# A graph-attention layer with residual and layernorm: the q projection by one level of Strassen's scheme over two groups at once

## The chip, the cores and the metric

The kernel runs on one core of one Trainium2 chip. The metric is the device time of one execution in microseconds (us). The engines in the profile are PE (matrix products, with PEld for its weight loads), DVE (vector), ACT (scalar), POOL (GpSimd) and SP (which here only issues DMAs).

## The reference

For each of 128 batches, x is 128 rows of 512 values and adj a 128x128 integer matrix:

```python
output = jnp.einsum('bni,io->bno', feature, weight)
q = jnp.einsum('bni,io->bno', feature, wq)
k = jnp.einsum('bni,io->bno', feature, wk)
alpha = jnp.einsum('bno,bmo->bnm', q, k)
alpha = jnp.maximum(alpha, 0.0) * (graph != 0).astype(alpha.dtype)
alpha = jax.nn.softmax(alpha, axis=1)
return jnp.einsum('bnm,bmo->bno', alpha, output)
...
x = _layernorm(x + _L0_gnn_ref(x, adj, L0_gnn_weight, L0_gnn_wq, L0_gnn_wk), axis=-1)
```

All inputs and the output are float32.

## The kernel before, in words

The batches are handled in 32 groups of 4 (PACK = 4); a batch inside a group is an element e. Since scores are x wq wk' x', the kernel forms M = wq wk' once (with D = 512 rows and columns), so that one projection q = x M and one product of q with x give the scores. To keep float32 precision every operand is split into a high part, rounded to the matrix engine's float32r format, and a low part, which is the remainder; every product is then three matmuls (hi·hi, hi·lo, lo·hi). ACT writes the high part as a copy (`x_hi`, `moving_hi`, `v_hi`, `probs_hi`), and DVE or POOL subtracts it from the full value to get the low part (`x_lo` on POOL, L400; `moving_lo`, `v_lo`, `probs_lo` on DVE, L443, L448, L467).

Per group, PE runs in this order, all written out by hand:

- `project(g, slot, o)` for the four 128-row chunks o of q (L268): 12 matmuls of 512 columns each, so 48 in a group. `attend(g-1, 3)`, the last product of the group before, stands after the first of the four.
- For each element: `right` (L293, 12 matmuls of 256 columns: the last quarter of V = x W, and the 128 columns of scores), `left` (L282, 12 matmuls of 384 columns: the rest of V), and `attend` of the element before (L304, 3 matmuls of 512 columns: probabilities times V). Element 0 has `left` first.

PSUM holds two banks for q (`q_psum`), two for the attention output (`out_psum`), and two pairs of banks for V and scores (`vs_psum`), used by even and odd elements. `right(e+2)` therefore waits for `v_lo_done` of element e, and `attend(e)` waits for `v_lo_done`, `probs_lo_done` of e and for the residual of element e-2.

DVE's program for an element from 2 on is: `mask_scores` (mask and relu of the scores, L455, and the row maximum, L458), `residual` of element e-2 (L475), `invert_sum`, `statistics` of e-2 (L480), `split_probs` (L467), `mean_variance`, `split_v` (L448), `normalise` of e-2 (L491, a subtract and multiply over 512 values). ACT runs `exponentials`, `split_probs`, `split_v`. POOL splits the next group's x while q is projected, and computes the inverse deviation (L405, L407). SP loads xT, rows and adj for one group in one DMA each and stores one group's output in one DMA. The groups run in a loop of two groups per turn on every engine (`steady_loop`), with the first three and the last two groups written out.

Of the kernel before, what the change touches and what calls it, by code (L numbers as in the profile page):

```python
# [13 lines left out]
PACK = 4  # L14
EPS = 1e-5
WARM_UP = 6


def graph_attention_layernorm(
# [8 lines left out]

# [5 lines left out]
    LEFT = 3 * P  # L46

    with ExitStack() as ctx:  # L48
        def sb(name, shape, dt):
            return ctx.enter_context(nc.sbuf_tensor(name, shape, dt))  # L50
# [6 lines left out]

        wqk_hi = sb("wqk_hi", [P, CH - 1, 2 * D], F32R)  # L60
        wqk_lo = sb("wqk_lo", [P, CH - 1, 2 * D], F32R)
        warm = sb("warm", [P, D], mybir.dt.bfloat16)
        w_raw = sb("w_raw", [P, CH, D], F32)
        m_hi = sb("m_hi", [P, CH, D], F32R)
        m_lo = sb("m_lo", [P, CH, D], F32R)
        moving_hi = sb("moving_hi", [P, CH, 8, P], F32R)
        moving_lo = sb("moving_lo", [P, CH, 8, P], F32R)

        xT_raw = sb("xT_raw", [P, CH, N], F32)
        x_hi = sb("x_hi", [P, 2, CH, N], F32R)  # L70
        x_lo = sb("x_lo", [P, 2, CH, N], F32R)

        v_hi = sb("v_hi", [P, PACK, D], F32R)
        v_lo = sb("v_lo", [P, PACK, D], F32R)

        adj = sb("adj", [P, 2, N], I32)
        mask = sb("mask", [P, N], F32)
        alpha = sb("alpha", [P, PACK, P], F32)
        neg_max = sb("neg_max", [P, PACK], F32)
        exps = sb("exps", [P, PACK, P], F32)  # L80
        exp_sum = sb("exp_sum", [P, PACK], F32)
        inv_sum = sb("inv_sum", [P, PACK], F32)
        probs_hi = sb("probs_hi", [P, PACK, P], F32R)
        probs_lo = sb("probs_lo", [P, PACK, P], F32R)

        x_rows = sb("x_rows", [P, 2, PACK, D], F32)
        y = sb("y", [P, 2, PACK, D], F32)
        wqk_raw = y[:, :, :, :].rearrange("p s (h e) d -> p (s h) (e d)", h=2)
        stats = sb("stats", [P, PACK, 6], F32)
        mean_var = sb("mean_var", [P, PACK, 2], F32)  # L90
        var_eps = sb("var_eps", [P, PACK], F32)
        eps = sb("eps", [P, 1], F32)
        minus_half = sb("minus_half", [P, 1], F32)
        rstd = sb("rstd", [P, PACK], F32)

        q_psum = psum("q_psum", [P, 2, N])
        out_psum = psum("out_psum", [P, 2, D])
        vs_psum = psum("vs_psum", [P, 2, 1024])  # L100
        V0, S0 = P, P + D

        wqk_loaded = [sem(f"wqk_loaded{c}") for c in range(CH)]
        w_loaded = sem("w_loaded")
        xT_loaded = sem("xT_loaded")
        adj_loaded = [sem(f"adj_loaded{s}") for s in range(2)]
        rows_loaded = [sem(f"rows_loaded{s}") for s in range(2)]
        y_stored = [sem(f"y_stored{s}") for s in range(2)]
# [4 lines left out]
        m_lo_done = sem("m_lo_done")  # L113
        w_hi_done = sem("w_hi_done")
        w_lo_done = sem("w_lo_done")
        x_hi_done = sem("x_hi_done")
        x_lo_done = sem("x_lo_done")
        q_summed = sem("q_summed")
        q_hi_done = sem("q_hi_done")
        q_lo_done = sem("q_lo_done")  # L120
        mask_done = sem("mask_done")

# [15 lines left out]
        rstd_done = sem("rstd_done")  # L138
        y_done = sem("y_done")
        constants_set = sem("constants_set")  # L140
        warm_set = sem("warm_set")
        last_stored = sem("last_stored")
# [4 lines left out]
        def reached(eng, semaphore, count):  # L147

            if isinstance(count, int) and count <= 0:
                return  # L150
            eng.wait_ge(semaphore, count)

        def steady_loop(engine_type, end):

            return nc.Fori(1, end, engines=(engine_type,), hint_back_edge=True)

        def over_groups(engine_type, phase):


            phase(0, -1, 1)  # L160
            phase(1, 0, 0)
            phase(2, 0, 1)
            with steady_loop(engine_type, GROUPS // 2 - 1) as p:
                phase(2 * p + 1, p, 0)
                phase(2 * p + 2, p, 1)
            last = GROUPS // 2 - 1
            phase(GROUPS - 1, last, 0)
            phase(GROUPS, last, 1)

        def is_first(g):  # L170
            return isinstance(g, int) and g == 0

        def is_past(g):
            return isinstance(g, int) and g >= GROUPS


        def count(g, e):

            return PACK * g + e + 1

        m_banks = [q_psum[:, 0, :], q_psum[:, 1, :], out_psum[:, 0, :], out_psum[:, 1, :]]
# [3 lines left out]
        def _(sp):  # L185
            def load_xT(g):

                reached(sp, x_hi_done, CH * g)
                reached(sp, x_lo_done, CH * g)
                sp.dma_start(xT_raw[:, :, :].rearrange("p c n -> p (c n)"), xT[g, :, :]).then_inc(xT_loaded, 16)  # L190

            def load_rows(g, slot):
                sp.dma_start(x_rows[:, slot, :, :].rearrange("p e d -> p (e d)"),
                             rows[g, :, :]).then_inc(rows_loaded[slot], 16)
# [3 lines left out]
            load_xT(0)  # L198
            sp.dma_start(w_raw[:, :, :].rearrange("p c n -> p (c n)"), w).then_inc(w_loaded, 16)
            sp.dma_start(adj[:, 0, :], adjT[0, :, :]).then_inc(adj_loaded[0], 16)  # L200
            load_rows(0, 0)
            load_xT(1)

            def phase(g, p, k):
                slot, other = 1 - k, k
                if not (isinstance(g, int) and g + 1 >= GROUPS):
                    reached(sp, mask_done, g)
                    sp.dma_start(adj[:, other, :], adjT[g + 1, :, :]).then_inc(adj_loaded[other], 16)
                    reached(sp, h_done, PACK * g)
                    load_rows(g + 1, other)  # L210
                if not is_first(g) and not is_past(g):
                    sp.wait_ge(y_done, PACK * g)
                    sp.dma_start(out[g - 1, :, :],
                                 y[:, other, :, :].rearrange("p e d -> p (e d)")).then_inc(y_stored[other], 16)
                if not (isinstance(g, int) and g + 2 >= GROUPS):
                    load_xT(g + 2)


            phase(0, -1, 1)
            phase(1, 0, 0)  # L220
            phase(2, 0, 1)
            with steady_loop(mybir.EngineType.SP, GROUPS // 2 - 2) as p:
                phase(2 * p + 1, p, 0)
                phase(2 * p + 2, p, 1)
            for g in range(GROUPS - 3, GROUPS):
                phase(g, (g - 1) // 2, (g - 1) % 2)
            for e in range(PACK):
                sp.wait_ge(y_done, count(GROUPS - 1, e))
                sp.dma_start(out[GROUPS - 1, :, e * D:(e + 1) * D], y[:, 1, e, :]).then_inc(last_stored, 16)
# [5 lines left out]
        def _(pe):  # L235
# [37 lines left out]
            def pair_is_free(g, e):  # L273

                reached(pe, v_lo_done, PACK * g + e - 1)
# [309 lines left out]
```

## Time and profile before

| what | value |
|---|---|
| time, median of 3 runs | 923.82 us (923.22 to 923.87) |
| span of the profiled execution | 919.5 us (its own time was not listed apart from the three runs; they lie 4.3 us above its span) |
| PE busy | 910.0 us, 99% |
| DVE busy | 629.7 us, 68% |
| ACT busy | 339.4 us, 37% |
| POOL busy | 271.1 us, 29% |
| DMA | 112.36 MB, mean 122 GB/s, 32.7% of 16 engines |

The busy time of PE counts overlapping matmuls once; the mean duration of one matmul (390 ns for 512 columns) is longer than its turn, because they are pipelined. So the price of a matmul is read from the distance of starts in the timeline, not from its duration. One group takes 27.94 us in the steady part: the same DVE instruction (the split of the first q chunk) starts at 411.00 us in one group and at 438.94 us in the next.

### The profile page before, as it was taken

What the parts mean: (1) busy time and instruction counts of PE and PEld (TensorE: products, weight loads), DVE (VectorE), ACT (ScalarE), POOL (GpSimd) and SP (SyncE); (2) the same over time, 40 slices, a digit from 0 to 9 for tenths busy, and PEclk for the clock granted to TensorE, in tenths of its full rate; (3) what the DMA queues carried; (4) which work ended last, traced back from release to release, by engine and by line L of the source; (5) the groups of instructions that cost most, each with busy time, mean ns of one, the idle gap of its engine ahead of it and who ended that gap; (6) DMA issues with size and microseconds to landing.
All of it is one profiled execution on the core that took longest, in us unless ns stands there. A gap on an engine that the chain in (4) does not pass through costs nothing.

```text
span 919.5 us, 14432 instructions
## 1 busy us (share of the span) xinstructions
PE 910.0 (99%) x5042; PEld 818.9 (89%) x5042; DVE 629.7 (68%) x1324; ACT 339.4 (37%) x780; POOL 271.1 (29%) x390
## 2 busy tenths in 40 slices
PE   9999999999999999999999999999999999999996
PEld 6998899988899988899988999888999888998885
DVE  4566776667776667766667766677766678666666
ACT  5333343333333333433333433333333334333322
POOL 2233321333322333312333213333223333133311
PEclk9999999999999999999999999999999999999998
DMA  7244222433223343123432223341233331234211
GB/s 306 94 150 149 98 97 103 148 148 148 77 98 122 148 148 125 68 106 145 148 148 94 100 103 148 148 148 71 98 127 148 148 119 74 106 145 148 91 47 47
DMA packets 19595, 112.36 MB, mean 122 GB/s; under 512 B 2176, under 2 KB 2176, under 8 KB 7296
## 3 DMA queue, kind: packets, MB, share of 16 engines
q1 hardware_dynamic: 19584, 112.21, 32.7%
q8 instruction: 8, 0.13, 0.1%
q14 instruction: 3, 0.02, 0.0%
HBM read 78.64 MB, written 33.55 MB: 122 GB/s over the span
## 4 chain that ended last, share of the span: by engine, by line
PE 99%; DVE 1%; ACT 0%; POOLq 0%; issue 0%; POOL 0%
PE q_psum L268 38%; PE vs_psum L282 29%; PE vs_psum L293 20%; PE out_psum L304 9%; PE out_psum L251 0%; PE q_psum L251 0%; PE q_psum L245 0%; PE vs_psum L239 0%; PE out_psum L245 0%; DVE stats L480 0%; DVE y L475 0%; DVE y L491 0%; DVE v_lo L448 0%; ACT v_hi L351 0%; POOLq L48 0%
## 5 line engine op out<-in xcount | busy, mean ns | idle before, releaser
L405 POOL TENSOR_TENSOR var_eps<-mean_var,eps 128x1 f32<-128x1 f32 x128 | 30.0, 234 | 616.6 <-DVE mean_var L487 616.6
L268 PE MATMUL q_psum<-x_hi,m_hi 128*128 128x512 f32 x512 | 203.0, 396 | 0.0
L268 PE MATMUL q_psum<-x_lo,m_hi 128*128 128x512 f32 x512 | 200.1, 391 | 0.0
L268 PE MATMUL q_psum<-x_hi,m_lo 128*128 128x512 f32 x512 | 199.5, 390 | 0.0
L400 POOL TENSOR_TENSOR x_lo<-xT_raw,x_hi 128x512 fp32r<-128x512 f32 x128 | 173.6, 1378 | 17.4 <-ACT x_hi L340 17.4
L282 PE MATMUL vs_psum<-moving_hi,x_lo 128*128 128x384 f32 x512 | 172.0, 336 | 0.0
L282 PE MATMUL vs_psum<-moving_hi,x_hi 128*128 128x384 f32 x512 | 171.8, 336 | 0.0
L282 PE MATMUL vs_psum<-moving_lo,x_hi 128*128 128x384 f32 x512 | 171.5, 335 | 0.0
L344 ACT ACTIVATE moving_hi<-q_psum 128x512 fp32r<-128x512 f32 x128 | 76.6, 598 | 251.3 <-PE q_psum L268 251.3
L443 DVE TENSOR_TENSOR moving_lo<-q_psum,moving_hi 128x512 fp32r<-128x512 f32 x128 | 87.7, 685 | 83.4 <-ACT moving_hi L344 83.4
L293 PE MATMUL vs_psum<-moving_hi,x_lo 128*128 128x256 f32 x512 | 144.8, 283 | 0.0
L293 PE MATMUL vs_psum<-moving_lo,x_hi 128*128 128x256 f32 x512 | 144.7, 283 | 0.0
L293 PE MATMUL vs_psum<-moving_hi,x_hi 128*128 128x256 f32 x512 | 144.5, 282 | 0.0
L491 DVE TENSOR_SCALAR y<-y,mean_var,rstd 128x512 f32<-128x512 f32 x128 | 124.9, 976 | 4.0 <-POOL rstd L407 0.7
L351 ACT ACTIVATE v_hi<-vs_psum 128x512 fp32r<-128x512 f32 x128 | 76.8, 600 | 129.3 <-DVE alpha L455 109.5
L268 PEld LDWEIGHTS q_psum<-x_hi,m_hi 128*128 128x128 f32 x512 | 96.1, 188 | 28.0 <-DVE moving_lo L443 7.8
L448 DVE TENSOR_TENSOR v_lo<-vs_psum,v_hi 128x512 fp32r<-128x512 f32 x128 | 88.6, 692 | 40.3 <-ACT v_hi L351 40.3
L268 PEld LDWEIGHTS q_psum<-x_hi,m_lo 128*128 128x128 f32 x512 | 96.1, 188 | 21.0
L268 PEld LDWEIGHTS q_psum<-x_lo,m_hi 128*128 128x128 f32 x512 | 96.2, 188 | 19.4
L455 DVE SCALAR_TENSOR_TENSOR alpha<-vs_psum,mask 128x128 f32<-128x128 f32 x128 | 36.7, 287 | 109.4 <-PE vs_psum L293 109.4
L355 ACT ACTIVATE exps<-alpha,neg_max 128x128 f32<-128x128 f32 x128 | 51.2, 400 | 142.9 <-DVE neg_max L458 139.5
L293 PEld LDWEIGHTS vs_psum<-moving_hi,x_hi 128*128 128x128 f32 x512 | 97.6, 191 | 2.9
(56 smaller groups left out, 1305.4 us busy)
## 6 DMA issues: line engine op xcount, KB each, us to landing
xT_raw<-xT SPq DMA_DIRECT2D x32, 1024.0 KB, 5.8
x_rows<-rows SPq DMA_DIRECT2D x32, 1024.0 KB, 4.8
y_rows<-y SPq DMA_DIRECT2D x31, 1024.0 KB, 4.3
adj<-adjT SPq DMA_DIRECT2D x32, 256.0 KB, 5.8
y<-wqkT SPq DMA_DIRECT2D x4, 512.0 KB, 5.3
w_raw<-w SPq DMA_DIRECT2D x1, 1024.0 KB, 11.1
y_rows<-y SPq DMA_DIRECT2D x4, 256.0 KB, 2.5
```

The lines of the kernel that those rows point to most:

```text
L268: mm = nc.tensor.matmul(bank, weights[:, i, o * P:(o + 1) * P], data[:, slot, i, :], start=(n == 0), stop=(n == 3 * CH - 1))
L282: mm = nc.tensor.matmul(vs_psum[:, e % 2, V0:V0 + LEFT], data[:, slot, i, e * P:(e + 1) * P], mov[:, i, 0:3, :], start=(n == 0), stop=(n = ...
L293: mm = nc.tensor.matmul(vs_psum[:, e % 2, V0 + LEFT:S0 + P], data[:, slot, i, e * P:(e + 1) * P], mov[:, i, 3:5 + e:1 + e, :], start=(n == ...
L304: mm = nc.tensor.matmul(out_psum[:, e % 2, :], pr[:, e, :], v[:, e, :], start=(n == 0), stop=(n == 2))
L344: nc.scalar.activation(moving_hi[:, o, 4:8, :], q_psum[:, o % 2, :].rearrange("p (e n) -> p e n", n=P), ACT.Copy).then_inc(q_hi_done, 1)
L351: nc.scalar.activation(v_hi[:, e, :], vs_psum[:, e % 2, V0:V0 + D], ACT.Copy).then_inc(v_hi_done, 1)
L355: nc.scalar.activation(exps[:, e, :], alpha[:, e, :], ACT.Exp, bias=neg_max[:, e:e + 1], accum_out=exp_sum[:, e:e + 1]).then_inc(exps_done, 1)
L400: nc.gpsimd.tensor_tensor(x_lo[:, slot, c, :], xT_raw[:, c, :], f32(x_hi[:, slot, c, :]), ALU.subtract).then_inc(x_lo_done, 1)
L443: nc.vector.tensor_tensor(moving_lo[:, o, 4:8, :], q_psum[:, o % 2, :].rearrange("p (e n) -> p e n", n=P), f32(moving_hi[:, o, 4:8, :]), A ...
L448: nc.vector.tensor_tensor(v_lo[:, e, :], vs_psum[:, e % 2, V0:V0 + D], f32(v_hi[:, e, :]), ALU.subtract).then_inc(v_lo_done, 1)
L455: nc.vector.scalar_tensor_tensor(alpha[:, e, :], vs_psum[:, e % 2, S0:S0 + P], 0.0, mask[:, e * P:(e + 1) * P], ALU.max, ALU.mult).then_in ...
L491: nc.vector.tensor_scalar(y[:, slot, e, :], y[:, slot, e, :], mean_var[:, e, 0:1], rstd[:, e:e + 1], ALU.subtract, ALU.mult).then_inc(y_do ...
```

## The change

Q = M' x is computed by one level of Strassen's scheme (in the Winograd form: 7 products and 15 sums in place of 8 products) over two groups at once. M is cut into 2x2 blocks of 256x256, x into 2x2 blocks of 256 rows by half of the columns (64 of the 128 rows of every element: HALF = 64). A unit is two groups; the units are [0], [1, 2], ..., [29, 30], [31]. Group 0 is projected as before. For the other units:

- PE runs 14 `product` calls (7 products, two 128-row halves j) of 6 matmuls each, with 512 columns (256 in the last unit): 84 matmuls for two groups where there were 96. Products go to six banks of `q_psum` and `vs_psum`, with the order 1, 6, 7, 5, 4, 3, 2 in each half. `attend` of the last element of the unit before stands after product 6 of the first half.
- POOL forms the four sums of x per group (`sum_t`, 512 values wide each, from `xT_raw` and `t_sum`), splits x (`split_x`, two instructions of 1024 per group in place of four of 512), splits the sums of even groups (`split_t`, two of 1024), splits six of the eight blocks of q (`split_c`, 512 each) and does the inverse deviation with one instruction in place of two.
- DVE adds the products (`sum_u2` to `sum_c11`, 7 per half, 14 per unit, each PSUM + SBUF to SBUF, 512 wide), splits the last two blocks of q, splits the sums of odd groups (`split_t`, two of 1024), and computes `add_eps` and `find_shift` (one value each). `normalise` leaves DVE.
- ACT copies product 1 of each half out of PSUM (`copy_p1`), takes the high parts of the sums of x and of the eight q blocks, and does `normalise` (an activation of 512 values).
- Rows and outputs are loaded and stored per element (256 KB) into a ring of 7, normalised in place. The mask is made in place in `adj`. All loops are written out; there is no loop instruction left.

Core of the diff, for PE:

```diff
-                for i in range(CH):
-                    for weights, data in ((m_hi, x_hi), (m_hi, x_lo), (m_lo, x_hi)):
-                        mm = nc.tensor.matmul(bank, weights[:, i, o * P:(o + 1) * P], data[:, slot, i, :],
-                                              start=(n == 0), stop=(n == 3 * CH - 1))
+                for jj in range(2):
+                    for tiles, x, t in (((m_hi, s_hi), x_hi, t_hi), ((m_hi, s_hi), x_lo, t_lo), ((m_lo, s_lo), x_hi, t_hi)):
+                        mm = nc.tensor.matmul(to, weight(tiles, k, jj, j), operand(x, t, u, k, jj),
+                                              start=(n == 0), stop=(n == 5))
...
+                    for j in range(2):
+                        for k in PRODUCTS:
+                            product(u, j, k)
+                            if j == 0 and k == 6:
+                                attend(here[0] - 1)
+                    pe.wait_ge(c11_done, nth(u, 0))
+                    left(here[0])
+                    right(here[0])
+                for e, E in enumerate(here[1:], 1):
+                    if e >= 2:
+                        pe.wait_ge(v_lo_done, E - 1)
+                    right(E)
+                    left(E)
+                    attend(E - 1)
```

The first `right` of a unit takes the chunks in the order 0, 2, 3, 1 and waits ahead of 0, of 3 and of 1 for the low parts of q that they need:

```diff
+                for i in (0, 2, 3, 1) if first else range(CH):
+                    if first and i == 0:
+                        pe.wait_ge(c_lo_done, 6 * (u - 1) + 4)
+                    if first and i == 3:
+                        pe.wait_ge(c_lo_done, 6 * u)
+                    if first and i == 1:
+                        pe.wait_ge(c_lo_late, 2 * u)
```

For POOL, in a unit (g is the next unit's first group, then its second):

```diff
+                    inverse_deviation(before[-2])
+                    if more:
+                        sum_t(g, 0)
+                    inverse_deviation(before[-1])
+                    if more:
+                        for n in range(1, 4):
+                            sum_t(g, n)
+                    for which in BLOCKS:
+                        split_c(u, 0, which)
+                    split_c(u, 1, 22)
+                    split_c(u, 1, 21)
+                for e, E in enumerate(here):
...
+                    if 0 < u < LAST and e < 2:
+                        split_x(2 * u + 1, e)
+                    if 0 < u < LAST - 1:
+                        g = 2 * u + 2
+                        if e == 3:
+                            for n in range(3):
+                                sum_t(g, n)
+                        if e == 4:
+                            sum_t(g, 3)
+                            split_x(g, 0)
+                        if e == 5:
+                            split_x(g, 1)
+                        if e == 6:
+                            split_t(g, 0)
+                        if e == 7:
+                            split_t(g, 1)
+                    if e >= 2:
+                        inverse_deviation(here[e - 2])
```

For DVE, the end of the products and the elements:

```diff
+                    sum_c11(u, 1)
+                    split_c(u, 12)
+                    split_c(u, 11)
+                    if u < LAST:
+                        split_t(2 * u + 1, 0)
+                mask_scores(here[0])
+                find_max(here[0])
+                split_v(here[0])
+                invert_sum(here[0])
+                mask_scores(here[1])
+                find_max(here[1])
+                split_probs(here[0])
...
+                for e, E in enumerate(here[2:], 2):
+                    mask_scores(E)
+                    if e >= 4:
+                        find_shift(here[e - 4])
+                    find_max(E)
+                    residual(here[e - 2])
+                    invert_sum(E)
+                    statistics(here[e - 2])
+                    split_probs(E)
+                    mean_variance(here[e - 2])
+                    split_v(E)
+                    add_eps(here[e - 2])
```

For ACT, the elements:

```diff
+                for e, E in enumerate(here[1:], 1):
+                    if e >= 4:
+                        normalise(here[e - 4])
+                    exponentials(E)
+                    split_probs(E)
...
+                    if 0 < u < LAST - 1 and e == 4:
+                        split_x(2 * u + 2, 0)
+                        split_x(2 * u + 2, 1)
+                    if 0 < u < LAST - 1 and e == 5:
+                        split_t(2 * u + 2, 0)
+                        split_t(2 * u + 2, 1)
+                    split_v(E)
```

## Rows read from the trace of the kernel before

**Rows 1.** Page, part 1: engine, busy us, share of span, instructions.
```profile
span 919.5 us, 14432 instructions
PE 910.0 (99%) x5042; PEld 818.9 (89%) x5042; DVE 629.7 (68%) x1324; ACT 339.4 (37%) x780; POOL 271.1 (29%) x390
```

**Rows 2.** Page, part 4: the chain that ended last, by engine, then by line.
```profile
PE 99%; DVE 1%; ACT 0%; POOLq 0%; issue 0%; POOL 0%
PE q_psum L268 38%; PE vs_psum L282 29%; PE vs_psum L293 20%; PE out_psum L304 9%; PE out_psum L251 0%; PE q_psum L251 0%; PE q_psum L245 0%; PE vs_psum L239 0%; PE out_psum L245 0%; DVE stats L480 0%; DVE y L475 0%; DVE y L491 0%; DVE v_lo L448 0%; ACT v_hi L351 0%; POOLq L48 0%
```

**Rows 3.** Timeline, PE: start us, duration, instruction; first matmul of each block.
```profile
410.86 0.39 PE L268 MATMUL q_psum<-x_hi,m_hi 128*128 128x512 f32 x1
413.60 0.39 PE L268 MATMUL q_psum<-x_hi,m_hi 128*128 128x512 f32 x1
...
428.36 0.34 PE L282 MATMUL vs_psum<-moving_hi,x_hi 128*128 128x384 f32 x1
430.44 0.39 PE L304 MATMUL out_psum<-v_hi,probs_hi 128*128 128x512 f32 x1
431.14 0.28 PE L293 MATMUL vs_psum<-moving_hi,x_hi 128*128 128x256 f32 x1
432.58 0.34 PE L282 MATMUL vs_psum<-moving_hi,x_hi 128*128 128x384 f32 x1
434.67 0.39 PE L304 MATMUL out_psum<-v_hi,probs_hi 128*128 128x512 f32 x1
```

**Rows 4.** Timeline, DVE while POOL splits x (brackets: idle before, releaser).
```profile
413.28 0.93 DVE L439 TENSOR_SCALAR mask<-adj 128x512 f32<-128x512 int32 x1 [0.20 <-DVE stats L480]
414.22 1.43 DVE L491 TENSOR_SCALAR y<-y,mean_var,rstd 128x512 f32<-128x512 f32 x1
416.36 1.51 DVE L491 TENSOR_SCALAR y<-y,mean_var,rstd 128x512 f32<-128x512 f32 x1
417.79 0.68 DVE L443 TENSOR_TENSOR moving_lo<-q_psum,moving_hi 128x512 fp32r<-128x512 f32 x1
```

**Rows 5.** Timeline, POOL: x splits of the same stretch, and four at the start.
```profile
23.27 5.04 POOL L400 TENSOR_TENSOR x_lo<-xT_raw,x_hi 128x512 fp32r<-128x512 f32 x4 [5.62 <-ACT x_hi L340]
...
412.64 2.73 POOL L400 TENSOR_TENSOR x_lo<-xT_raw,x_hi 128x512 fp32r<-128x512 f32 x2
415.33 0.36 POOL L405 TENSOR_TENSOR var_eps<-mean_var,eps 128x1 f32<-128x1 f32 x1
415.78 0.55 POOL L407 TENSOR_TENSOR rstd<-var_eps,minus_half 128x1 f32<-128x1 f32 x1
416.29 2.73 POOL L400 TENSOR_TENSOR x_lo<-xT_raw,x_hi 128x512 fp32r<-128x512 f32 x2
```

**Rows 6.** Timeline, DVE, one element in steady state, with POOL idle until its normalise.
```profile
432.78 0.29 DVE L455 SCALAR_TENSOR_TENSOR alpha<-vs_psum,mask 128x128 f32<-128x128 f32 x1 [0.33 <-PE vs_psum L293]
434.75 0.35 DVE L467 SCALAR_TENSOR_TENSOR probs_lo<-exps,inv_sum,probs_hi 128x128 fp32r<-128x128 f32 x1
435.50 0.69 DVE L448 TENSOR_TENSOR v_lo<-vs_psum,v_hi 128x512 fp32r<-128x512 f32 x1 [0.30 <-ACT v_hi L351]
436.13 0.55 DVE L491 TENSOR_SCALAR y<-y,mean_var,rstd 128x512 f32<-128x512 f32 x1
```

**Rows 7.** Timeline, ACT, the same element.
```profile
433.43 0.40 ACT L355 ACTIVATE exps<-alpha,neg_max 128x128 f32<-128x128 f32 x1 [2.18 <-DVE neg_max L458]
434.15 0.40 ACT L360 ACTIVATE probs_hi<-exps,inv_sum 128x128 fp32r<-128x128 f32 x1 [0.23 <-DVE inv_sum L463]
434.87 0.60 ACT L351 ACTIVATE v_hi<-vs_psum 128x512 fp32r<-128x512 f32 x1 [0.31 <-PE vs_psum L282]
```

**Rows 8.** Timeline, start of the kernel: 1024-wide splits on ACT and DVE.
```profile
5.52 1.06 ACT L365 ACTIVATE wqk_hi<-y 128x1024 fp32r<-128x1024 f32 x1 [3.50 <-DMA y<-wqkT]
6.61 1.22 DVE L497 TENSOR_TENSOR wqk_lo<-y,wqk_hi 128x1024 fp32r<-128x1024 f32 x1 [5.47 <-ACT wqk_hi L365]
```

**Rows 9.** Timeline, DVE, element 0 of a group: scores, and its last split.
```profile
422.97 0.29 DVE L455 SCALAR_TENSOR_TENSOR alpha<-vs_psum,mask 128x128 f32<-128x128 f32 x1 [2.29 <-PE vs_psum L293]
425.24 0.35 DVE L467 SCALAR_TENSOR_TENSOR probs_lo<-exps,inv_sum,probs_hi 128x128 fp32r<-128x128 f32 x1
```

More of the change, by code:

```diff
@@ new lines, in graph_attention_layernorm @@
+        xT_raw = sb("xT_raw", [P, CH, PACK, P], F32)
+        t_sum = sb("t_sum", [P, 4, 2, PACK * HALF], F32)
+        TMP_BASE = at[0]
+        tmp = sb("tmp", [P, 2, 4, N], F32)
+        adj = sb("adj", [P, 2, N], I32)
+        ROWS_BASE = at[0]
+        x_rows = sb("x_rows", [P, RING, D], F32)
+        V_BASE = at[0]
+        v_hi = sb("v_hi", [P, 2, D], F32R)
+        v_lo = sb("v_lo", [P, 2, D], F32R)
+        alpha = sb("alpha", [P, 2, P], F32)
+        exps = sb("exps", [P, 2, P], F32)
@@ L147, in reached @@
         def reached(eng, semaphore, count):
[L149 to L181, printed above, removed]
+            if count > 0:
+                eng.wait_ge(semaphore, count)
+        def nth(u, j):
+            return 2 * (u - 1) + j + 1
+        def products(u, j, k):
+            return 14 * (u - 1) + 7 * j + PRODUCTS.index(k) + 1
@@ L198, in _ @@
             load_xT(0)
+            load_xT(1)
             sp.dma_start(w_raw[:, :, :].rearrange("p c n -> p (c n)"), w).then_inc(w_loaded, 16)
[L200 to L216, printed above, removed]
@@ L219, in _ @@
[L219 to L229, printed above, removed]
@@ new lines, in _ @@
+            load_xT(3)
+            for u in range(1, LAST + 1):
+                if u < LAST:
+                    load_adj(2 * u)
+                for E in elements(u - 1)[-4:]:
+                    store_and_load(E)
+                if u < LAST - 1:
+                    load_xT(2 * u + 2)
+                for e, E in enumerate(elements(u)[:-4]):
+                    store_and_load(E)
+                    if e == 0:
+                        load_adj(2 * u + 1)
+                    if e == 2 and u < LAST - 1:
+                        load_xT(2 * u + 3)
@@ L234, in _ @@
+            for E in elements(LAST):
+                store(E)
+            for s in range(RING):
+                sp.wait_ge(y_stored[s], 16 * ((ELEMENTS - 1 - s) // RING + 1))
         @block.tensor
@@ L285, in left, with right @@
                 mm.then_inc(left_summed, 1)
-            def right(g, slot, e):
-                n = 0
-                for i in range(CH):
+            def right(E):
+                slot, n, q, u = E // PACK % 3, 0, q_block(E), unit_of(E // PACK)
+                first = u > 0 and E == elements(u)[0]
+                for i in (0, 2, 3, 1) if first else range(CH):
[5 more added lines that the diff above has]
+                        pe.wait_ge(c_lo_late, 2 * u)
@@ L332, in _ @@
-            over_groups(mybir.EngineType.PE, phase)
+            for u in range(LAST + 1):
+                here = elements(u)
+                if u == 0:
+                    for o in range(CH):
+                        project(o)
+                    pe.wait_ge(w_lo_done, CH)
+                    pe.wait_ge(q0_lo_done, 1)
+                    left(0)
+                    pe.wait_ge(q0_lo_done, CH)
+                    right(0)
+                else:
+                    for j in range(2):
[12 more added lines that the diff above has]
+                    attend(E - 1)
@@ L559 @@
+            tail = elements(LAST)
+            find_shift(tail[0])
+            residual(tail[2])
+            statistics(tail[2])
+            mean_variance(tail[2])
+            add_eps(tail[2])
+            find_shift(tail[1])
+            residual(tail[3])
+            statistics(tail[3])
+            mean_variance(tail[3])
+            add_eps(tail[3])
+            find_shift(tail[2])
+            find_shift(tail[3])
 def kernel(x, adj, L0_gnn_weight, L0_gnn_wq, L0_gnn_wk):
```

818 lines of the change are left out of this document (564 added, 254 removed).

## The prediction, made before the result was known

> **What bounds the kernel now.** I read the page's busy shares first, then the chain that ended last, then PE's timeline. PE is busy for 99% of the span and DVE for 68% [rows 1]; the chain lies on PE for 99%, 38% of it in the projection [rows 2]. So the kernel is bound by the number of columns that PE streams, and only fewer columns, with no new wait on PE, make it faster. The timeline prices PE's blocks by the distance of their starts [rows 3]: a projection chunk of 12 matmuls 2.74 us (0.228 each), a `left` 2.08, an `attend` 0.70, a `right` 1.44 (0.12 per matmul of 256 columns). An element takes 4.23 us.
>
> **What is removed.** Fifteen units lose 12 matmuls each: 15 × 12 × 0.228 = 41.0 us. In the last unit 84 matmuls of 256 columns (84 × 0.12 = 10.1) stand for 48 of 512 (10.9): 0.9 us. Together 42 us, and a span of 919.5 − 42 = 877.5 if PE never waits. The strided operand (runs of 64) is not in the trace; `right` reads two separate blocks at the same rate per column as `left`, so I take no cost, with 0 to 2% of the products' 285 us (0 to 6 us) as bounds.
>
> **Engine load.** Per unit (53 us of PE): DVE loses `normalise` (8 × 0.55 to 1.5) and eight splits, gains 14 sums of 0.68, two splits of 0.68, two of 1.22 [rows 4, 8] and 16 tiny ones: about 40 us of 53. POOL splits 512 values in 5.04/4 = 1.26 us [rows 5]; it gets 8 sums (10 us), four splits of 1024 (10), two more (5), six of 512 (7.6) and 8 × 0.55: 37 us, 70% where it was 29%. ACT stays under two thirds. No engine becomes the bound by its sum; what matters is where each operation lies. Take t = 0 at a unit's first product, a product being 1.37 us, a result reaching the next engine 0.2 us after PE's block ends (a `right` ends at 432.58, its `alpha` starts at 432.78) [rows 3, 6].
>
> *Products.* PE reaches product 2 of the first half at 8.9 us, the second half at 10.2, `left` at 19.8, the first `right` at 21.85, its chunk 3 at 22.6, its chunk 1 at 22.9. DVE starts with two residuals and their statistics, the second at 3.6 us, and then makes the first sums at 5.0, 5.7, 6.5, 7.2 (c22), 8.8 (c21, after the mask), 9.5 (c12), 10.4 (c11). PE needs the first of these at 10.2 and the last at 19.8: two microseconds and more to spare. Hidden. The second half's sums end with c12 at 19.3 and c11 at 20.65, as they follow PE's last products.
>
> *The last splits of q.* POOL ends c21 at about 20.65 and its next instruction is `split_x`, 2.5 us. DVE's split of c12 can start at 20.6, of c11 at 21.3; PE wants both by 22.9. With no interference they end at 22.0: hidden, with 0.9 to spare. Here the trace decides. With POOL splitting x, `normalise` took 1.43 and 1.51 us, against 0.55 with POOL idle, and the mask 0.93; a split that reads q from PSUM kept its 0.68 [rows 4, 6]. The two x splits of 412.64 end at 415.33, and the `normalise` queued at 414.22 ends at 415.65; POOL's tiny addition at 415.33, next in line, takes till 415.69 [rows 4, 5]. So the two engines exclude each other for a whole instruction, where DVE works from SBUF alone. The 14 sums read PSUM and are safe. The splits of q, of the sums of x, of the probabilities, and `find_shift` have all operands in SBUF. No row shows a DVE instruction with two SBUF tensors beside POOL. The bounds are no wait (as the PSUM rows) and a whole POOL instruction, 2.5 us (as `normalise`). I take the latter, since the row nearest in where its operands lie is `normalise`.
>
> The Trainium skill says the same of just these (SBUF — State Buffer, Who interferes with whom): a DVE instruction with two SBUF inputs contends with a GpSimd one that reads SBUF, and the second fully blocks. Were it one input that counted, the sum would be that of the first rival.
>
> Then, taking turns: c12 ends at 21.3, POOL (waiting since 20.65) holds the port to 23.8, c11 ends at 24.5, and PE's chunk 1 starts 1.6 us late. POOL's second `split_x` holds it to 27.0, so DVE's `split_t` of 1.1 us ends at 28.1, and only behind it in DVE's queue stands `alpha` of element 0, whose scores were there at 25.1. From `alpha` to the end of `probs_lo` is 2.6 us [rows 9]: 30.7, while PE reaches `attend` at 24.95 + 1.44 + 2.08 = 28.5. That is 2.3 us more: 3.9 us per unit, bounds 0 and 6.
>
> *Elements 4 and 5.* In the kernel before, `attend(e)` has 434.67 + 4.23 = 438.90 as its turn and `v_lo` ends at 436.2 [rows 3, 6]: 2.7 us to spare. ACT now runs, between `probs_hi` and `v_hi`, two splits of 1024: 2.0 us [rows 8], for e = 4 and again e = 5, and `normalise` (0.5) ahead of `exps`; DVE's `find_shift` stands between `alpha` and the maximum. With `alpha` at 0, `exps` comes at 1.0 instead of 0.65, `probs_hi` at 1.7, the x splits from 2.1, `v_hi` at 4.1 instead of 2.1, and `v_lo` ends at 5.4 [rows 6, 7]: in time for `attend(4)` at 6.1. But DVE waits in order for it, so `alpha(5)` is 1.3 us late, and the same chain ends 0.7 to 0.8 us after `attend(5)`'s turn. With POOL's sums and splits blocking `find_shift` (0.3 to 1 us each) and `probs_lo`, I make it 1.6. At element 7, `probs_lo` meets POOL's last `split_t` and `attend(7)` is late by 0 to 0.8: 0.4. Together 2.0 us in 14 units, bounds 0.7 and 5.
>
> *Start.* Before the first pair ACT and DVE take the sums of M, their splits and x of group 1. DVE's queue between the low part of M and the last low part of q grows by some 8 us, against 13 us of PE work there: 2 to 8 us late, I take 4. The rows and outputs by element move the same bytes with six elements of lead, at 33% of the queues' time: nothing. Written-out loops: the trace's own written-out groups show no PE idle; nothing.
>
> *Sum.* 877.5 + 15 × 3.9 (58.5) + 14 × 2.0 (28) + 4 = 968 us of span. The runs lie 4.3 us above the span: **972 us**, slower by 5%.
>
> **Rivals.**
> - *No exclusion for two SBUF tensors.* Only the ACT queue costs: 877.5 + 14 × 0.8 (11.2) + 3 = 891.7, plus 4.3: 896 us. For it: DVE's tensor-tensor rows beside POOL are undisturbed, though all read PSUM. With PE's waits wholly covered 883; with the strided operand's 6 us, 905.
> - *Exclusion, but the turns fall well.* If DVE, issuing back to back, keeps the port over c12, c11 and `split_t`, the first `right` is not late and element 0 loses at most 1.5. Then 877.5 + 15 × 1 + 14 × 1.5 + 4 + 4.3 = 922 us, 905 to 935. It decides between faster and slower: all waits together must stay under 2.6 us per unit (42 − 3 over 15).
> - *The change does not reach PE's time*, as where the strided operand streams at half rate: 15 × 84 × 0.228 = 287 us more, over 1160. Neither the 64-long runs nor anything in the rows points to it; 2%.
>
> **How the numbers follow.** A wait of my forecast's kind, 935 to 990 us: 0.53. Turns that fall well, 905 to 935: 0.15, two thirds of it below 922. No exclusion, 883 to 905: 0.30. The half rate: 0.02. The likeliest case's own range is 935 to 990; as cases of both signs hold most of the chance, the range over all leaves out a tenth at the lower end and a tenth above: 889 to 988. What this kernel's measurement can tell is about 0.2%. Faster 0.39, same 0.03, slower 0.58.
>
> **What would show it.** In the changed kernel: DVE's rows for the q splits at the end of the products should show durations near 2 us or more instead of 0.68, with POOL's `split_x` in the same stretch, and PE should idle ahead of chunk 1 of the first `right` and ahead of `attend` of elements 0 and 5, some 6 us a unit. The sums from PSUM should stay at 0.68, a product at 1.37. I am wrong if those SBUF splits keep 0.69 beside a POOL at work, or if PE idles under 2.6 us per unit; a product over 1.4 us would be the operand; PE idle ahead of a product would mean that the sums are late, which I hold to be hidden.

## The result and the profile after

The changed kernel takes 949.03 us (median of 4 runs, 948.4 to 949.32) where the kernel before takes 923.85: a ratio of 1.0273, 95% interval 1.0258 to 1.0288. It is slower by 2.7%. The forecast was slower, 972 us with a range of 889 to 988.

The page of the changed kernel answers to [rows 1] and [rows 2]:

```profile
span 946.6 us, 13869 instructions
PE 879.5 (93%) x4898; PEld 787.9 (83%) x4898; DVE 735.9 (78%) x1626; ACT 495.7 (52%) x948; POOL 585.2 (62%) x445
...
PE 78%; DVE 13%; issue 5%; ACT 3%; DMA 0%; POOL 0%; ACTq 0%
```

PE is busy for 30.5 us less than before, and idle for 67 us of the span where it was idle for 9.5. The chain that ended last lay on PE for 99%; 22% of it now lies elsewhere, 13% on DVE. The groups by line and shape show which of DVE's instructions grew (busy us, mean ns | idle before them and the releaser):

```profile
L795 DVE TENSOR_TENSOR moving_lo<-tmp,moving_hi 128x512 fp32r<-128x512 f32 x30 | 50.8, 1692 | 1.5
L752 DVE TENSOR_TENSOR t_lo<-t_sum,t_hi 128x1024 fp32r<-128x1024 f32 x30 | 69.4, 2312 | 0.0
L820 DVE SCALAR_TENSOR_TENSOR probs_lo<-exps,inv_sum,probs_hi 128x128 fp32r<-128x128 f32 x128 | 81.5, 637 | 7.5 <-ACT probs_hi L545 7.5
L758 DVE TENSOR_TENSOR tmp<-vs_psum,tmp 128x512 f32<-128x512 f32 x105 | 68.9, 680 | 11.1 <-PE vs_psum L435 10.0
L825 DVE TENSOR_TENSOR v_lo<-vs_psum,v_hi 128x512 fp32r<-128x512 f32 x128 | 86.8, 678 | 56.3 <-ACT v_hi L534 54.0
```

In the first three groups, whose instructions have two SBUF tensors, the mean is longer than the work: 1.69 us for 512 values, 2.31 for 1024 (1.22 in [rows 8]), 0.64 for the probabilities (0.35 in [rows 6]). Not every one of them is held: half of the 1024-wide ones still take 1.22 us or little more. The ones that read PSUM keep 0.68. This is the end of one unit's products and the start of its elements, first on DVE, then on POOL, then the only two idle places of PE there (timeline; "x2" is two instructions in a row):

```profile
477.78 0.69 DVE L758 TENSOR_TENSOR tmp<-q_psum,tmp 128x512 f32<-128x512 f32 x1 [0.67 <-PE q_psum L435]
478.39 3.48 DVE L795 TENSOR_TENSOR moving_lo<-tmp,moving_hi 128x512 fp32r<-128x512 f32 x2
481.80 3.41 DVE L752 TENSOR_TENSOR t_lo<-t_sum,t_hi 128x1024 fp32r<-128x1024 f32 x1
485.13 0.28 DVE L802 SCALAR_TENSOR_TENSOR alpha<-vs_psum,adj 128x128 f32<-128x128 f32 x1
...
478.46 5.67 POOL L641 TENSOR_TENSOR x_lo<-xT_raw,x_hi 128x1024 fp32r<-128x1024 f32 x2
...
481.93 0.39 PE L460 MATMUL vs_psum<-moving_hi,x_hi 128*128 128x256 f32 x1 [1.01 <-DVE moving_lo L795]
487.79 0.50 PE L470 MATMUL out_psum<-v_hi,probs_hi 128*128 128x512 f32 x1 [1.71 <-DVE probs_lo L820]
```

The first of the two q splits has a record of its own of 0.68 us, to 479.07, so it passes at once. POOL takes its turn: its first x split is recorded from 478.46 to 481.32. The second q split ends at 481.87, and PE's chunk 1 of the first `right` starts at 481.93. POOL's second x split ends at 484.13, the sums' split that it holds at 485.2, and `alpha`, next in DVE's queue, starts only at 485.13 (neighbouring records overlap by some 0.1 us), so `attend(0)` waits. POOL is held too: its two x splits take 5.67 us together, where each takes 2.40 in the first experiment below, in which they do not meet DVE's splits.

Two groups took 55.88 us before (27.94 each); a unit takes 56.7. Laid beside each other by PE's starts, the two spans differ as follows. The start, up to the first matmul for group 1, takes 57.66 us instead of 44.05: +13.6. Units 1 to 14 (to the start of unit 15's work) take 797.2 instead of 782.4: +14.8. Unit 15: +0.3. The last group and the tail: −1.5. Together +27.1, which is 946.6 − 919.5.

### The profile page after: what moved, and what is told of

It is laid out like the page before. It is cut to its first block, busy times and chain, and to the rows that moved or that the text cites. A ratio compares the mean times of both kernels' runs of the same rounds, so it can differ in the third digit from the quotient of the medians.

```text
span 946.6 us, 13869 instructions
## 1 busy us (share of the span) xinstructions
PE 879.5 (93%) x4898; PEld 787.9 (83%) x4898; DVE 735.9 (78%) x1626; ACT 495.7 (52%) x948; POOL 585.2 (62%) x445
## 4 chain that ended last, share of the span: by engine, by line
PE 78%; DVE 13%; issue 5%; ACT 3%; DMA 0%; POOL 0%; ACTq 0%
PE vs_psum L444 21%; PE vs_psum L435 18%; PE vs_psum L460 15%; PE q_psum L435 13%; PE out_psum L470 10%; DVE moving_lo L795 4%; DVE v_lo L825 1%; DVE t_lo L752 1%; DVE tmp L758 1%; ACT v_hi L534 1%; ACT moving_hi L528 1%; DVE alpha L802 1%; DVE x_lo L746 1%; DVE moving_lo L863 1%; DVE probs_lo L820 1%
## 5 line engine op out<-in xcount | busy, mean ns | idle before, releaser
L682 POOL TENSOR_TENSOR rstd<-var_eps,minus_half 128x1 f32<-128x1 f32 x128 | 71.8, 561 | 295.5 <-DVE var_eps L845 295.5
L551 ACT ACTIVATE x_rows<-x_rows,shift,rstd 128x512 f32<-128x512 f32 x128 | 102.6, 814 | 147.6 <-DVE shift L850 147.6
L641 POOL TENSOR_TENSOR x_lo<-xT_raw,x_hi 128x1024 fp32r<-128x1024 f32 x60 | 157.0, 2628 | 35.4 <-ACT x_hi L507 35.4
L676 POOL TENSOR_TENSOR moving_lo<-tmp,moving_hi 128x512 fp32r<-128x512 f32 (+1 forms) x96 | 118.8, 1259 | 19.8 <-ACT moving_hi L528 19.8
L460 PEld LDWEIGHTS vs_psum<-moving_hi,x_hi 128*128 128x128 f32 x512 | 97.9, 191 | 30.7 <-DVE moving_lo L795 18.3
L758 DVE TENSOR_TENSOR tmp<-q_psum,tmp 128x512 f32<-128x512 f32 (+1 forms) x112 | 74.6, 672 | 59.5 <-PE q_psum L435 56.6
L528 ACT ACTIVATE moving_hi<-tmp 128x512 fp32r<-128x512 f32 (+1 forms) x128 | 77.7, 609 | 74.5 <-DVE tmp L758 74.2
L460 PEld LDWEIGHTS vs_psum<-moving_lo,x_hi 128*128 128x128 f32 x512 | 98.0, 191 | 4.3
L444 PEld LDWEIGHTS vs_psum<-moving_hi,x_hi 128*128 128x128 f32 x512 | 96.7, 189 | 2.4 <-issue 1.8
L460 PEld LDWEIGHTS vs_psum<-moving_hi,x_lo 128*128 128x128 f32 x512 | 98.4, 192 | 0.0
L444 PEld LDWEIGHTS vs_psum<-moving_lo,x_hi 128*128 128x128 f32 x512 | 96.6, 189 | 0.6
L444 PEld LDWEIGHTS vs_psum<-moving_hi,x_lo 128*128 128x128 f32 x512 | 96.1, 188 | 0.0
L836 DVE BATCH_NORM_STATS2 stats<-x_rows 128x6 f32<-128x512 f32 x128 | 87.2, 681 | 0.6
```

What stands on the lines that cost most here:

```text
L444: mm = nc.tensor.matmul(vs_psum[:, E % 2, V0:V0 + LEFT], data[:, slot, i, E % PACK, :], mov[:, i, 0:3, :], start=(n == 0), stop=(n == 3 * ...
L460: mm = nc.tensor.matmul(vs_psum[:, E % 2, V0 + LEFT:S0 + P], data[:, slot, i, E % PACK, :], mov[:, i, 3:q + 1:q - 3, :], start=(n == 0), s ...
L528: nc.scalar.activation(q_out(moving_hi, u, chunk, h), c, ACT.Copy).then_inc(c_hi_done, 1)
L551: nc.scalar.activation(x_rows[:, E % RING, :], x_rows[:, E % RING, :], ACT.Identity, bias=shift[:, c:c + 1], scale=rstd[:, c:c + 1]).then_ ...
L641: nc.gpsimd.tensor_tensor(x_lo[:, g % 3, 2 * part:2 * part + 2, :, :], xT_raw[:, 2 * part:2 * part + 2, :, :], f32(x_hi[:, g % 3, 2 * part ...
L676: nc.gpsimd.tensor_tensor(q_out(moving_lo, u, chunk, h), c, f32(q_out(moving_hi, u, chunk, h)), ALU.subtract).then_inc(c_lo_done, 1)
```

## Experiments

All kernels below start from the changed kernel unless said otherwise; the kernel before ran beside them at 923.4 to 923.5 us.

### POOL waits for DVE ahead of its two x splits

```diff
                     if 0 < u < LAST and e < 2:
+                        if e == 0:
+                            pool.wait_ge(t_lo_odd, 2 * u - 1)
+                        else:
+                            pool.wait_ge(probs_lo_done, here[1] + 1)
                         split_x(2 * u + 1, e)
```

> POOL's two x splits at the start of a unit's elements wait: the first until DVE has split the first half of the odd group's sums, the second until probs_lo of element 1 is written. Nothing else changes; the work is the same. Theory (a DVE instruction with two SBUF tensors and a POOL instruction that reads SBUF exclude each other for a whole instruction): DVE's split of block 11 falls from 2.7 us to 0.7, the sums' split behind it from 3.4 to 1.2, the idle time of PE ahead of chunk 1 of the first right (1.0 us) and ahead of attend(0) (1.7 us) goes, some 3 us in each of 15 units: 949 - 45 + up to 8 us of new waits where POOL's later work meets elements 4 and 5 = 904 to 915 us. Rival (the DVE splits are slow by themselves, from their strided outputs or because the queue ahead of them is late): they keep 2.7 and 3.4 us, and the time stays at 949 us or grows.

Measured: 911.2 us (908.16 to 912.6), ratio to the kernel before 0.9857 (0.9837 to 0.9877). The same stretch of its timeline, DVE and then POOL:

```profile
459.94 1.47 DVE L799 TENSOR_TENSOR moving_lo<-tmp,moving_hi 128x512 fp32r<-128x512 f32 x2
461.33 1.22 DVE L756 TENSOR_TENSOR t_lo<-t_sum,t_hi 128x1024 fp32r<-128x1024 f32 x1
462.94 0.29 DVE L806 SCALAR_TENSOR_TENSOR alpha<-vs_psum,adj 128x128 f32<-128x128 f32 x1 [0.39 <-PE vs_psum L460]
...
462.63 2.40 POOL L641 TENSOR_TENSOR x_lo<-xT_raw,x_hi 128x1024 fp32r<-128x1024 f32 x1 [2.58 <-DVE t_lo L756]
466.87 2.40 POOL L641 TENSOR_TENSOR x_lo<-xT_raw,x_hi 128x1024 fp32r<-128x1024 f32 x1 [1.84 <-DVE probs_lo L824]
```

The same instructions with the same operands take 1.47 and 1.22 us in place of 3.48 and 3.41, DVE now waits for PE's scores and not the reverse, and both idle places of PE are gone from all 15 units. Four lines of waiting turn a loss of 2.7% into a gain of 1.4%. PE's idle time ahead of `attend(5)` grew from 0.35 to some 0.87 us in 13 of 14 units, and to 2.36 in one: the new wait that was expected. POOL's sums come at another time there, and DVE's `find_shift` ahead of the row maximum of element 4, which took 0.15 us in 13 of 14 units of the changed kernel, now takes 0.75 to 1.21 us in 13 of 14, behind one of those sums.

### POOL writes in those two places and reads nothing

```diff
                     if 0 < u < LAST and e < 2:
-                        split_x(2 * u + 1, e)
+                        pool.wait_ge(x_hi_done, 2 * (2 * u + 1) + e + 1)
+                        nc.gpsimd.memset(f32(x_lo[:, (2 * u + 1) % 3, 2 * e:2 * e + 2, :, :]), 0.0).then_inc(x_lo_done, 1)
```

> The same two POOL instructions are replaced in their places by memsets of the same 1024-wide outputs, so POOL writes SBUF there and reads nothing; the low part of x of the odd groups is left out by that. Exclusion by reads: DVE's split of block 11 and of the sums run at 0.7 and 1.2 us beside the memsets, and the time is 949 - 45 = 904 us, with 3 us either way. Exclusion of any POOL instruction that touches SBUF: they are still held, each for the length of a memset (about 1 us), and the time is 915 to 925 us. The splits are slow by themselves: 949 us.

This kernel leaves out the low part of x of the odd groups. Measured: 911.27 us (911.07 to 911.45), ratio 0.9869 (0.9853 to 0.9886). DVE and POOL in its timeline:

```profile
459.69 1.48 DVE L796 TENSOR_TENSOR moving_lo<-tmp,moving_hi 128x512 fp32r<-128x512 f32 x2
461.08 1.22 DVE L753 TENSOR_TENSOR t_lo<-t_sum,t_hi 128x1024 fp32r<-128x1024 f32 x1
...
459.73 1.85 POOL L719 MEMSET x_lo<- 128x1024 f32 x2
```

The two memsets run beside both q splits and the first 0.5 us of the sums' split, from 459.73 to 461.58, and hold none of them. So it is POOL's reading of SBUF that excludes these DVE instructions with two SBUF inputs, and the memset, which only writes, does not. The time lies 7 us above the 904 expected; `attend(4)` and `attend(5)` idle for 0.3 and 0.8 us a unit here, where it was 0.35 together in most units. `find_shift` of element 4 is held in all 14 units (1.21 us in nearly all), where the changed kernel had it held in one. The rows of DVE and POOL say why: in the changed kernel, in a usual unit and in the one that was held, and then here:

```profile
157.26 0.15 DVE L850 SCALAR_TENSOR_TENSOR shift<-mean_var,rstd 128x1 f32<-128x1 f32 x1
157.38 1.30 POOL L665 TENSOR_TENSOR t_sum<-xT_raw,t_sum 128x512 f32<-128x512 f32 x1
...
441.15 1.21 DVE L850 SCALAR_TENSOR_TENSOR shift<-mean_var,rstd 128x1 f32<-128x1 f32 x1
441.06 1.28 POOL L665 TENSOR_TENSOR t_sum<-xT_raw,t_sum 128x512 f32<-128x512 f32 x1
...
149.82 1.21 DVE L851 SCALAR_TENSOR_TENSOR shift<-mean_var,rstd 128x1 f32<-128x1 f32 x1
149.73 1.28 POOL L665 TENSOR_TENSOR t_sum<-xT_raw,t_sum 128x512 f32<-128x512 f32 x1
```

In the usual unit `find_shift` starts 0.12 us ahead of POOL's sum and is done in 0.15; in the two others the sum starts 0.09 us ahead of it, and one value per partition takes 1.21 us. A tenth of a microsecond of phase decides.

### The start in another order

The core of the edit: POOL waits ahead of group 1's sums for DVE's split of x of group 1 (`pool.wait_ge(x_lo_early, 2)`), and on DVE and ACT

```diff
                     split_q0(0)
+                    split_q0(1)
+                    make_mask(0)
                     dve.wait_ge(m_copied, 2)
...
-                    split_q0(1)
-                    make_mask(0)
                     split_q0(2)
-                    for n in range(4):
-                        split_s(n)
                     split_q0(3)
```

with `split_s` behind `split_v` of element 1, and on ACT `s_hi` and then `split_t(1, ...)` behind the last chunk of q0.

> Only the start is reordered: POOL begins the sums of group 1 when DVE has split x of group 1, DVE splits all four chunks of q0 ahead of the splits of the sums of M, ACT takes the high parts of those sums after the last chunk of q0. Theory (at the start PE waits 7.8 us ahead of the first right because DVE's w, x and sum splits stand in its queue ahead of the last chunk of q0 and are stretched by POOL): that wait falls to under 1 us, with it the stretch at 1.2 GHz behind it, and the time is 949 - 8 to 10 = 939 to 941 us; some 1 to 3 us may come back in elements 2 and 3, where the splits of the sums of M now lie: 939 to 944. Rival (the start is bound by the load of w, which now comes behind a second x): no change, 949 us.

Measured: 945.78 us (943.87 to 946.89), ratio 1.0247 (1.023 to 1.0264); only 3.3 us of the 8 to 10. In the changed kernel the start looks like this on DVE, PE, and in the windows (us in the window, busy us and count of PE, PEld, DVE, ACT, POOL, granted clock, DMA share, GB/s):

```profile
19.90 5.83 DVE L863 TENSOR_TENSOR moving_lo<-w_raw,moving_hi 128x512 fp32r<-128x512 f32 x4
25.66 4.55 DVE L746 TENSOR_TENSOR x_lo<-xT_raw,x_hi 128x1024 fp32r<-128x1024 f32 x2
30.73 2.26 DVE L877 TENSOR_TENSOR s_sum<-m_sum 128x512 f32<-128x512 f32 x1
36.36 4.02 DVE L881 TENSOR_TENSOR s_lo<-s_sum,s_hi 128x512 fp32r<-128x512 f32 x4
40.31 0.68 DVE L870 TENSOR_TENSOR moving_lo<-vs_psum,moving_hi 128x512 fp32r<-128x512 f32 x1
...
41.04 0.58 PE L460 MATMUL vs_psum<-moving_hi,x_hi 128*128 128x256 f32 x1 [7.76 <-DVE moving_lo L870]
44.19 0.42 PE L460 MATMUL vs_psum<-moving_hi,x_lo 128*128 128x256 f32 x1
44.41 0.41 PE L460 MATMUL vs_psum<-moving_hi,x_hi 128*128 128x256 f32 x1
...
35.00:40.00 5.00, 0.00 (x0) 0.00 (x0) 5.00 (x7) 1.06 (x2) 3.63 (x3) 0.61 0.07 25
40.00:45.00 5.00, 3.96 (x18) 3.96 (x19) 1.56 (x4) 0.50 (x2) 0.00 (x0) 0.50 0.00 0
```

DVE works without a break from 19.90 us to the split of the last chunk of q0 at 40.31, and 16.7 of these 20.4 us are the two-tensor instructions shown, stretched beside POOL's sums and splits. Behind PE's 7.8 us of idleness its granted clock is 0.50, the lower level of 1.2 GHz, and its 256-column matmuls start 0.21 us apart in place of 0.12; the 24 of the two `right` calls cost 2.2 us by that. With the new order the first two groups take (DVE, then PE's idle places):

```profile
17.84 2.49 DVE L863 TENSOR_TENSOR moving_lo<-w_raw,moving_hi 128x512 fp32r<-128x512 f32 x4
33.80 2.26 DVE L820 SCALAR_TENSOR_TENSOR probs_lo<-exps,inv_sum,probs_hi 128x128 fp32r<-128x128 f32 x1
37.55 4.50 DVE L746 TENSOR_TENSOR x_lo<-xT_raw,x_hi 128x1024 fp32r<-128x1024 f32 x2 [1.42 <-ACT x_hi L507]
...
36.11 0.50 PE L470 MATMUL out_psum<-v_hi,probs_hi 128*128 128x512 f32 x1 [1.61 <-DVE probs_lo L820]
44.06 0.47 PE L470 MATMUL out_psum<-v_hi,probs_hi 128*128 128x512 f32 x1 [3.46 <-DVE v_lo L825]
54.48 0.47 PE L435 MATMUL vs_psum<-t_hi,s_hi 128*128 128x512 f32 x1 [2.36 <-POOL t_lo L669]
```

The w splits fall from 5.83 to 2.49 us and the wait of 7.8 us goes, but three waits of 7.4 us together take its place: DVE and POOL have the work of group 2 still before them. The load of w, the rival, was not the bound. The edit changes the order on three engines at once, so it does not tell what POOL's interference cost from what the order of the queues cost.

### find_shift with one SBUF tensor, and normalise behind the v split

```diff
-                nc.vector.scalar_tensor_tensor(shift[:, c:c + 1], mean_var[:, c, 0:1], -1.0, rstd[:, c:c + 1],
-                                               ALU.mult, ALU.mult).then_inc(shift_done, 1)
+                nc.vector.tensor_scalar(shift[:, c:c + 1], mean_var[:, c, 0:1], rstd[:, c:c + 1], -1.0,
+                                        ALU.mult, ALU.mult).then_inc(shift_done, 1)
...
-                    if e >= 4:
-                        normalise(here[e - 4])
                     exponentials(E)
...
                     split_v(E)
+                    if e >= 4:
+                        normalise(here[e - 4])
```

> find_shift is written with one SBUF tensor and a scalar operand in place of two SBUF tensors, and ACT normalises in an element after the v split in place of ahead of the exponentials. Theory: the row maximum is no longer held behind a blocked find_shift (1.2 us in element 4) and the exponentials start 0.8 us earlier, so that attend(4) and attend(5) of 14 units lose their idle 0.35 to 1.3 us: 949 - 7 = 942 us, 940 to 945. Rival (the two ACT splits of 1024 between the probabilities and v_hi bind alone): attend(5) is as late as before, 949 us.

Measured: 936.31 us (934.49 to 937.54), ratio 1.0134 (1.0117 to 1.015): 12.7 us less than the changed kernel, where 7 were expected. The idle places ahead of `attend(4)` and `attend(5)` are gone in every unit, and those ahead of the first `right` and of `attend(0)` stay at 1.0 and 1.7 us. The next two runs take its halves apart.

Only the form of `find_shift`:

> Of the shift edit only the form of find_shift: one SBUF tensor and a scalar operand, normalise stays ahead of the exponentials. Exclusion of two-tensor operations: find_shift in element 4 falls from 1.2 to 0.2 us and a part of the 12.7 us comes, 3 to 6 us: 943 to 946. If the ACT queue alone made attend(5) late: 949.

Measured: 948.21 us (947.35 to 949.4), ratio 1.0272 (1.0256 to 1.0288): its runs overlap with those of the changed kernel. My expectation of 3 to 6 us missed, since it took the held `find_shift` of one unit (1.21 us) for the rule. PE still idles 0.45 us ahead of `attend(5)`.

Only ACT's order:

> Of the shift edit only ACT's order: normalise behind the v split, find_shift as it was. The normalise took 0.8 us ahead of the exponentials of elements 4 and 5 where 0.5 was counted: most of the 12.7 us comes from here, 938 to 942 us. If find_shift's wait for POOL was the cause: 945 to 949.

Measured: 938.76 us (938.39 to 939.0), ratio 1.0165 (1.015 to 1.0181). So 10.3 us of the 12.7 are ACT's order, and the rival named for the fourth experiment, that the two 1024-wide splits on ACT bind alone, is refuted: they stay, and the wait goes. Both edits together give 2.4 more by the medians. The traces account for about 1 of it: with ACT's order alone `find_shift` is still held in one unit of 14 (1.20 us), and there PE still idles 0.39 us ahead of `attend(5)`. The rest is no more than the spread of the runs (934.49 to 937.54). Here are elements 4 and 5 in the changed kernel (ACT, DVE, PE):

```profile
157.45 0.81 ACT L551 ACTIVATE x_rows<-x_rows,shift,rstd 128x512 f32<-128x512 f32 x1 [1.99 <-DVE shift L850]
158.17 0.39 ACT L539 ACTIVATE exps<-alpha,neg_max 128x128 f32<-128x128 f32 x1
159.19 1.99 ACT L507 ACTIVATE x_hi<-xT_raw 128x1024 fp32r<-128x1024 f32 x2
164.50 1.99 ACT L515 ACTIVATE t_hi<-t_sum 128x1024 fp32r<-128x1024 f32 x2
...
157.26 0.15 DVE L850 SCALAR_TENSOR_TENSOR shift<-mean_var,rstd 128x1 f32<-128x1 f32 x1
161.69 0.69 DVE L825 TENSOR_TENSOR v_lo<-vs_psum,v_hi 128x512 fp32r<-128x512 f32 x1 [1.91 <-ACT v_hi L534]
167.00 0.69 DVE L825 TENSOR_TENSOR v_lo<-vs_psum,v_hi 128x512 fp32r<-128x512 f32 x1 [1.18 <-ACT v_hi L534]
...
167.80 0.47 PE L470 MATMUL out_psum<-v_hi,probs_hi 128*128 128x512 f32 x1 [0.35 <-issue]
```

`normalise` takes 0.8 us and pushes the exponentials; the two ACT splits of 2.0 us stand behind them; DVE waits 1.9 and 1.2 us for `v_hi`; and `attend(5)`, whose turn was at 167.27 (its `left` starts at 165.19), starts at 167.80. The page calls the releaser "issue"; the rows show `v_lo` ending at 167.69.

### All repairs together

The edits of the first, the third and the fourth experiment in one kernel:

> The edits of the first three repairs together: POOL's waits ahead of its two x splits, the reordered start, find_shift with one SBUF tensor and normalise behind the v split. Theory (three separate places where exclusion or queue order makes PE wait): the gains add, 911.2 - 12.7 - 3.2 = 895 us, 893 to 899, and PE idles only at the start. If the places are coupled (POOL, now later by its waits, pushes its sums and splits into elements 4 to 7): 900 to 908 us. Either is faster than the kernel before (923.5).

Measured: 886.34 us (883.95 to 887.02), ratio 0.959 (0.9577 to 0.9603), below the 893 to 899 expected. The gains more than add: 62.7 us where the parts gave 53.8. The first repair had lengthened the wait ahead of `attend(5)` by 0.5 us in most units and by 2.0 in one, some 8 us in all by PE's listed idle time, and with the fourth edit that wait is gone. The new form of `find_shift` does its part of that. In all 14 units it now lies wholly inside one of POOL's sums, and is not held:

```profile
200.81 0.20 DVE L854 TENSOR_SCALAR shift<-mean_var,rstd 128x1 f32<-128x1 f32 x1
200.47 1.28 POOL L664 TENSOR_TENSOR t_sum<-xT_raw 128x512 f32<-128x512 f32 x1
```

The two halves of the fourth edit were not run apart beside the first repair, so how much of the gain is the form's and how much ACT's order's stays open.

Then the start once more:

```diff
                     split_v(E)
+                    if u == 0 and e == 1:
+                        split_x(2, 0)
+                        split_x(2, 1)
+                    if u == 0 and e == 2:
+                        split_t(2, 0)
+                        split_t(2, 1)
```

(on ACT, in place of the same calls ahead of `split_v` of elements 1 and 3; POOL's `split_t(2, ...)` one element earlier; DVE's `split_x(2, ...)` behind `split_v` of element 1).

> As the run of all three, with the start ordered once more: DVE and ACT finish probs and v of element 1 ahead of splitting x of group 2, and ACT and POOL split the sums of group 2 one element earlier. Theory: of the 7.5 us that PE still idled in the start after the first reordering, the 2.4 ahead of product 6 of the first unit and part of the 3.5 ahead of attend(1) go: 2 to 5 us under the run of all three. Rival: DVE has too much to do in group 0 whatever the order, and the time is the same within 1 us.

Measured: 882.33 us (879.67 to 883.44), ratio to the kernel before 0.9551 (0.9538 to 0.9565): 4.5% faster than the kernel before and 7.0% faster than the changed one. The wait ahead of product 6 is gone; one of 1.6 us ahead of `attend(0)` and one of 3.8 ahead of `attend(1)` stay. Its page and the first product of two units in a row on PE:

```profile
span 878.8 us, 13899 instructions
PE 863.6 (98%) x4898; PEld 787.0 (90%) x4898; DVE 714.8 (81%) x1626; ACT 495.7 (56%) x948; POOL 573.0 (65%) x445
...
420.26 0.39 PE L435 MATMUL vs_psum<-x_hi,m_hi 128*128 128x512 f32 x1
473.13 0.39 PE L435 MATMUL vs_psum<-x_hi,m_hi 128*128 128x512 f32 x1
```

A unit takes 52.87 us, 3.0 less than two groups before, and that is what one level of Strassen's scheme is worth here when nothing holds PE: 12 matmuls of 0.228 us (2.7), and 0.09 us a group by which one matmul of the old projection started late (0.32 us behind the one before it, at 444.26 for example; why was not tested). DVE has a larger busy share (81%) than in the slower kernel, and its two-tensor splits of probabilities are still held, for up to 2.3 us; they just no longer lie where PE waits for them.

## Why the prediction was right, and where it was not

The side, slower, and the cause of the waits in the units were right, and the number was 23 us too high. The waits in the units were put 28 us too high and the start 11 us too low; that these partly cancel is luck.

- *What is removed.* 42 us were forecast. The last kernel shows 3.0 us a unit, 45 us over 15 units. The strided operand costs nothing, as taken: a product takes 1.37 us.
- *Sums of products hidden.* Right: no PE idle place stands inside the products of any unit but the first; the sums from PSUM keep 0.68 us beside POOL.
- *The last splits of q and element 0.* The mechanism and even the order of turns were those forecast: c12 passes, POOL's x split goes next, c11 after it, then the second x split, then `split_t`, then `alpha`. Forecast were 1.6 and 2.3 us of idle PE; measured are 1.0 and 1.7, and at most 0.2 more each by the distance of PE's starts. POOL's 1024-wide split takes 2.4 us, not 2.5, and the last split ended at 3.5 us behind the first's start where I had 3.9. The rule of the Trainium skill (SBUF — State Buffer, Who interferes with whom) that a DVE instruction with two SBUF inputs contends with a GpSimd one that reads SBUF, and not with one that only writes, agrees with both halves of the measurement: the sums' split takes 3.41 us beside the x split, 1.22 where it follows on the q splits beside the memsets. My own reading of the rows, that DVE need only work from SBUF alone, went too far: `find_shift` with one SBUF tensor takes 0.20 us inside a sum of POOL (the run of all repairs).
- *Elements 4 and 5.* This term of the sum was oversized: 2.0 us a unit forecast, 0.35 listed (0.5 against its turn) in 13 of 14 units. The ACT queue's part, 0.7 to 0.8 without exclusion, was near. The surcharge for a held `find_shift` came in one unit only, which idled 0.49 and 0.80. That the others went free is luck of phase and no fault in the mechanism: `find_shift` starts 0.12 us ahead of POOL's sum there, and in the first two experiments, where POOL's sums come at another time, it is held in nearly every unit. The surcharge for `attend(7)` did not come at all.
- *The start.* This term was undersized: 4 us forecast, 13.6 measured to the first matmul of group 1, and 1.5 more behind product 1. I counted DVE's added work by its bare length (8 us) and did not apply to it the exclusion on which the rest of the forecast rests: the four w splits took 5.8 us instead of 2.5, the two x splits 4.6 instead of 2.4, the first sum of M 2.3, the four splits of the sums 4.0 instead of 2.5. Nor did I count the lower clock behind the wait. How much of the 7.8 us is the stretching and how much the order of the queues is not shown: ACT's high part of the last chunk came only at 35.48, itself behind the sums of M.
- *What lies around the span.* 4.3 us were added as before; the changed kernel's runs lie 1.8 us above their spans.

By its own steps: the waits in units came to about 3.9 us for 5.9 forecast (−28 us over 14 units), the start to 11 more than forecast, the products to 3 less, the frame to 2.5 less.

The rival without exclusion (896 us) is refuted by the first two experiments. The rival in which the turns fall well (922 us) needed DVE to keep its turn over instructions issued back to back. It did not: the high part for the sums' split was there at 476.61, that split stood right behind c11, and POOL's second x split still went between them. From c12 to c11 this was not put to the test, since ACT's high part of c11 ended at 479.14, 0.07 us behind c12's split. The third rival, the half rate, is refuted by the product's 1.37 us.

## What to carry to other kernels

When work is spread over DVE and POOL to free PE, count not only each engine's busy share but which DVE instructions have two SBUF tensors and which POOL instruction can stand beside them: here each such meeting cost up to the whole POOL instruction (2.4 us), even for a DVE instruction of one value per partition (0.15 us became 1.21), and it costs PE only if it lies just ahead of something PE waits for. Two semaphore waits on POOL at that place, one for each of its two splits, were worth 38 us of 949 here. And a queue's step that nobody needs soon (`normalise`, a split for the next unit) belongs behind the ones that someone needs, even on an engine that is half idle.

## What was not expected

- Repairs were not additive: the gain of all together was 63 us, where the parts gave 37.8, 3.3 and 12.7, in sum 54, mostly because one repair lengthened a wait that another one removed.
- The changed form of `find_shift` is worth next to nothing in the changed kernel (0.8 us, within the spread), as it is held in one unit of 14 there.
- ACT's `normalise` (a copy with scale and bias of one value per partition, 512 wide, SBUF to SBUF) takes 0.81 us, where a plain copy of 512 takes 0.58 to 0.62.
- Runs of kernels without loop instructions lay 1.8 us above their spans, runs of the kernel before 4.3. The cause was not tested.
